# Keeping the residual of a small transformer block with features on the rows, accumulated in one PSUM bank

### What is the reference?

```python
# per batch element: x (64, 256), ctx (1601, 256); 16 heads of 16, 4 kv heads, 8 experts
x = x + cross_attention(layernorm(x), ctx)          # Wq, Wk, Wv, Wo with biases
def attn(h):                                        # causal, 64 tokens
    h = h + global_latent_attn(rmsnorm(h, norm1_w), ...)   # k, v over a 64-wide latent
    h = h + local_gqa_attn(rmsnorm(h, norm2_w), ...)       # both: rope, qk-norm, softmax, @ wo
    return h
x = x + attn(layernorm(x))                          # the inner h starts as layernorm(x)
def ffn(h):                                         # top-1 of 8 experts
    probs = softmax(h @ router_w.T + router_b)
    e = argmax(probs)
    return (h @ expert_w[e].T + expert_b[e]) * max(probs)
x = x + ffn(layernorm(x))
```

### What was edited?

The residual is held with features on the rows (`x1_t`, `a1_t`, `x2_t`: 128 partitions, two groups of 64 tokens). The projections take the weights as the stationary operand and the attention output as the moving one, so their result comes out in that layout, and the residual itself is accumulated in one PSUM bank (`x_ps`): `project_x` puts the centred input there, `project_out` adds the cross attention, and both layers' outputs are added by further matmuls. `turn_rows` and `keep_turned` go; VectorE copies the bank once (layer 1, experts) or adds `a_t` (layer 2). The sum of squares of a token is now a matmul of the squared residual with a column of ones, in token halves (`sum_squares`), and one more matmul with a square of ones gives it on every row for `a_scale`. The means are separate matmuls of one column (`add_mean`), and their sum is added at the very end. The bias `bv` is added to `o_n`, so `project_bias` goes. Item B moves from in front of score step 13 to behind the sum of step 13. The masks of both layers are written ahead of layer 1; fillers are fewer or elsewhere. The key and query scale precedes the token scale on ScalarE. In the experts' stage, VectorE waits for `mean_full` ahead of the router's softmax, the residual goes into the fold by two matmuls with the identity, and ScalarE scales the third expert in place of the fourth.

```diff
-          ("P", 9), ("S", 11), ("S", 12), ("A", 7), ("P", 10), ("P", 11), ("A", 8), ("A", 9), ("B",), ("S", 13), ("A", 10),
-          ("A", 11), ("A", 12), ("A", 13), ("P", 12), ("P", 13)]
+          ("P", 9), ("S", 11), ("S", 12), ("A", 7), ("P", 10), ("P", 11), ("A", 8), ("A", 9), ("S", 13), ("A", 10),
+          ("A", 11), ("A", 12), ("A", 13), ("B",), ("P", 12), ("P", 13)]
...
+        x1_t, a_t, a1_t, x2_t = (sb(n, [P, DC, NQ]) for n in ("x1_t", "a_t", "a1_t", "x2_t"))
+        squared = sb("squared", [P, DC, NQ])
...
+        x_ps, mean_ps = bank[0][:, 0:P], bank[0][0:NQ, P:P + 1]
+        qk_ps, sl_ps = bank[1], banks[:, 4:8]
+        v_ps = [bank[4][:, 4 * NQ + i * GL * DH:4 * NQ + (i + 1) * GL * DH] for i in range(2)]
+        ss_ps = [bank[5][:, 4 * NQ + i:4 * NQ + i + 1] for i in range(2)]
+        a_ps, ss2_ps = bank[6][:, 4 * NQ:5 * NQ], bank[3][:, 0:1]
         ol_ps = bank[3][:, 0:REP * 2 * VW].rearrange("p (h f) -> p h f", h=REP)
-        att_ps, ot_ps, kt_ps = bank[1], bank[2][:, P:2 * P], bank[2][:, 2 * P:4 * P]
+        att_ps, q_turn_ps, ot_ps, kt_ps = bank[1][:, 0:P], bank[1][:, 2 * P:3 * P], bank[2][:, P:2 * P], bank[2][:, 2 * P:4 * P]
...
             pool.wait_ge(a_scaled, 1)
-            pool.wait_ge(src_ready, 1)
-            pool.tensor_scalar(a[:], x1[:], a_scale[:], None, ALU.mult).then_inc(a_ready, 1)
-            pool.wait_ge(means_ready, 2)
-            pool.wait_ge(src_ready, 2)
-            pool.tensor_scalar(x1a[:], a1[:], mean_sum[:, 1:2], None, ALU.subtract).then_inc(pool_step, 1)
-            pool.wait_ge(pool_step, 2)
-            pool.tensor_tensor(x1a[:], x1a[:], x1[:], ALU.add).then_inc(x1a_ready, 1)
-            pool.wait_ge(means_ready, 3)
-            pool.wait_ge(src_ready, 3)
-            pool.tensor_scalar(x2[:], x2c[:], mean_sum[:, 2:3], None, ALU.add).then_inc(x2_ready, 1)
+            pool.wait_ge(ht_ready, 1)
+            pool.tensor_tensor(a_t[:], x1_t[:], a_scale[:].unsqueeze(1).to_broadcast([P, DC, NQ]), ALU.mult).then_inc(a_ready, 1)
...
-            def project_bias():
-                pe.wait_ge(bias_ready, 1)
-                pe.wait_ge(o_ready, 1)
-                for i, part in enumerate((bv_wo_hi, bv_wo_lo)):
-                    pe.matmul(out_ps[:, 0:DM + 1], ones[:], part[:], start=False, stop=True, skip_group_check=True)
+            halves = [slice(f * NQ, (f + 1) * NQ) for f in range(2)]
+            def project_x():
+                pe.wait_ge(xbo_centred, 1)
+                pe.wait_ge(p_ready, 2 * LAST_OF[0] + 2)
+                for f in range(DC):
+                    pe.matmul(x_ps[:, f * NQ:(f + 1) * NQ], x_bo[0:NQ, f * P:(f + 1) * P], ident[0:NQ, 0:NQ], start=(f == 0),
+                              stop=True, skip_group_check=True)
             def project_out(c):
                 pe.wait_ge(o_ready, c + 1)
-                for f in range(2):
-                    ins = pe.matmul(out_ps[f * NQ:(f + 1) * NQ, 0:DM], o_n[:, c, :], wo[:, c, :],
+                pe.wait_ge(wo_centred, 1)
+                for f in range(DC):
+                    ins = pe.matmul(x_ps[:, f * NQ:(f + 1) * NQ], wo[:, c, f * P:(f + 1) * P], o_n[:, c, :],
                                     start=False, stop=True, skip_group_check=True)
                 if c == DC - 1:
                     ins.then_inc(out_full, 1)
+            def mask_scores(i):
+                pe.matmul(sl_ps[:, i, 0:4 * NQ], ident_b[:], mask_b[:].unsqueeze(1).to_broadcast([P, 4, NQ]),
+                          start=True, stop=True, skip_group_check=True)
+            def add_mean(mean_at, src):
+                for e in range(2):
+                    ins = pe.matmul(mean_ps, src(e), wo_mean[:, mean_at, e:e + 1], start=False, stop=True, skip_group_check=True)
+                return ins
+            def sum_squares(out, start):
+                for c in range(DC):
+                    for tok in halves:
+                        ins = pe.matmul(out[tok], squared[:, c], ones[:, 0:1].bitcast(F32), start=(start and c == 0), stop=True,
+                                        skip_group_check=True)
+                return ins
             def combine_up():
                 pe.wait_ge(down_loaded, 16)
@@ -656,50 +679,56 @@
                 elif item[0] == "C":
                     combine_up()
                 else:
-                    project_bias()
+                    project_x()
                     project_out(0)
-            halves = [slice(f * NQ, (f + 1) * NQ) for f in range(2)]
             pe.wait_ge(small_ready, 2)
             pe.wait_ge(late_loaded, 16)
+            pe.wait_ge(p_ready, 2 * LAST_OF[2] + 2)
+            mask_scores(0)
+            mask_scores(1)
             keep_clock(2)
             project_out(1)
-            def turn_rows(n, src):
-                keep_clock(2)
-                pe.wait_ge(src_ready, n)
-                for c in range(DC):
-                    ins = pe.transpose(turn_ps[:, c * NQ:(c + 1) * NQ], src[0:NQ, c * P:(c + 1) * P], ident[0:NQ, 0:NQ])
-                ins.then_inc(h_full, 1)
+            mask_scores(2)
+            mask_scores(3)
             for L in range(2):
                 n = L + 1
-                turn_rows(n, (x1, a1)[L])
+                src = (x1_t, a1_t)[L]
+                sl = sl_ps[:, :, L * 2 * NQ:(L + 1) * 2 * NQ]
                 pe.wait_ge(wlat_ready, 2 if L == 0 else 4)
-                keep_clock(1)
                 pe.wait_ge(ht_ready, n)
-                for at, out, full in ((slice(0, QKH), qk_ps, qk_full), (slice(QKH, QKV), v_ps, v_lat_full)):
-                    for e in range(DC):
-                        for f, tok in enumerate(halves):
-                            ins = pe.matmul(out[tok, 0:at.stop - at.start], h_t[:, e, :], w_lat[L][:, e, f, at],
-                                            start=(e == 0), stop=(e == DC - 1))
-                    ins.then_inc(full, 1)
-                if L:
-                    pe.wait_ge(el_ready, 2)
-                for i in range(2 * GL):
-                    pe.matmul(sl_ps[:, i, :], ident_b[:], mask_b[:].unsqueeze(1).to_broadcast([P, 2, NQ]),
-                              start=True, stop=True)
-                keep_clock(6)
+                for e in range(DC):
+                    for f, tok in enumerate(halves):
+                        ins = pe.matmul(qk_ps[tok, 0:QKH], src[:, e, :], w_lat[L][:, e, f, 0:QKH],
+                                        start=(e == 0), stop=(e == DC - 1))
+                ins.then_inc(qk_full, 1)
+                pe.wait_ge(squared_ready, n)
+                sum_squares(ss_ps[L], False).then_inc(ss_full, 1)
+                for e in range(DC):
+                    for f, tok in enumerate(halves):
+                        ins = pe.matmul(v_ps[L][tok], src[:, e, :], w_lat[L][:, e, f, QKH:QKV],
+                                        start=False, stop=True, skip_group_check=True)
+                ins.then_inc(v_lat_full, 1)
+                if L == 0:
+                    for c in range(DC):
+                        ins = pe.matmul(a_ps, ones[:].bitcast(F32), squared[:, c], start=False, stop=True, skip_group_check=True)
+                    ins.then_inc(a_full, 1)
+                    keep_clock(2)
+                else:
+                    pe.wait_ge(wo_centred, 2)
+                    for e in range(2):
+                        for f in range(DC):
+                            pe.matmul(x_ps[:, f * NQ:(f + 1) * NQ], wo_lat_c[:, e, f * P:(f + 1) * P], ol_t[:, e * NQ:(e + 1) * NQ],
+                                      start=False, stop=True, skip_group_check=True)
                 pe.wait_ge(kn_ready, n)
-                pe.wait_ge(vone_ready, n)
                 pe.transpose(kt_ps[:, 0:P], kn[:].rearrange("p a g d -> p (a g d)"), ident)
                 pe.wait_ge(qn_ready, n)
                 q_turn = qn[:].rearrange("p h d -> p (h d)")
                 pe.transpose(kt_ps[:, P:2 * P], q_turn[:, 0:P], ident).then_inc(k_turned, 1)
-                pe.transpose(turn_ps[:, P:2 * P], q_turn[:, P:2 * P], ident).then_inc(q_turned, 1)
+                pe.transpose(q_turn_ps, q_turn[:, P:2 * P], ident).then_inc(q_turned, 1)
                 keep_clock(2)
                 pe.wait_ge(qt_ready, n)
                 pe.wait_ge(kt_ready, n)
@@ -708,7 +737,7 @@
                         i = GL * r + g
                         at = slice(32 * i, 32 * i + DH)
                         for tok in halves:
-                            ins = pe.matmul(sl_ps[tok, i, :], kq_t[at, tok], q_t[at, :, tok],
+                            ins = pe.matmul(sl[tok, i, :], kq_t[at, tok], q_t[at, :, tok],
                                             start=False, stop=True, skip_group_check=True)
                     ins.then_inc(sl_full, 1)
                 keep_clock(1)
@@ -722,45 +751,60 @@
                         ins = pe.matmul(ol_ps[:, 2 * g + r], e_s[:, GL * r + g, :], v_one[:, g].rearrange("p f d -> p (f d)"),
                                         start=True, stop=True)
```

(205 more changed lines are left out.)

9 lines of the change are left out of this document (4 added, 5 removed).

### What did one profiled run look like?

The page is one execution under the profiler, slowest core; times in us unless marked ns, Lnnn a source line. Parts: engine busy times, 40 slices in busy tenths (PEclk is TensorE's granted clock), DMA queues, the critical chain, the costliest instruction groups (busy, mean ns, idle before and its releaser), DMA issues.

```text
span 92.2 us, 2474 instructions; the slowest of 8 cores (90.7 to 92.2 us)
## 1 busy us (share of the span) xinstructions
PE 82.5 (89%) x1032; PEld 57.5 (62%) x1032; DVE 51.0 (55%) x107; ACT 39.8 (43%) x94; POOL 32.5 (35%) x54
## 2 busy tenths in 40 slices
PE   5999578979999999999998999979989998999970
PEld 1375347748888887997867989644444363545420
DVE  0347175777667505697779999263612352235810
ACT  5147197942332266628208556205641363123020
POOL 7000000399995009686607995000400330012000
PEclk9999999999999999999999999999999999999997
DMA  2979899999730000000000000000000000000001
GB/s 22 315 175 241 274 322 299 235 241 328 249 142 0 0 0 7 0 0 7 0 7 7 4 7 0 7 0 0 7 0 0 0 0 0 7 0 0 0 0 28
DMA packets 3099, 6.76 MB, mean 73 GB/s; under 512 B 328, under 2 KB 1936, under 8 KB 2960
## 3 DMA queue, kind: packets, MB, share of 16 engines
q1 hardware_dynamic: 3088, 6.60, 26.0%
HBM read 6.53 MB, written 0.07 MB: 72 GB/s over the span
## 4 chain that ended last, share of the span: by engine, by line
PE 62%; DVE 15%; DMA 9%; ACT 6%; issue 3%; SPq 2%; DVEq 0%
PE banks L477 11%; DMA raw<-ctx_dram 9%; PE banks L563 8%; PE banks L577 5%; PE banks L413 4%; PE banks L750 4%; PE banks L599 4%; DVE maxima L965 4%; PE banks L559 4%; PE banks L733 2%; PE banks L722 2%; PE banks L529 2%; PE banks L516 2%; PE banks L686 2%; PE banks L463 2%
## 5 line engine op out<-in xcount | busy, mean ns | idle before, releaser
L393 POOL TENSOR_TENSOR p_sum<-probs 128x256 f32<-128x256 f32 x22 | 15.9, 753 | 12.9 <-ACT probs L845 11.1
L965 DVE TENSOR_REDUCE maxima<-banks 128x2 f32<-128x896 f32 (+4 forms) x11 | 15.1, 1369 | 7.8 <-PE banks L529 5.2
L845 ACT ACTIVATE probs<-banks 128x512 f32<-128x512 f32 (+1 forms) x28 | 13.7, 571 | 12.7 <-PE banks L563 12.7
L413 PE MATMUL banks<-ident_b 128*128 128x512 bf16 x39 | 11.3, 382 | 0.0
L563 PE MATMUL banks<-qb_hi,k_lo 64*128 64x256 f32 (+1 forms) x52 | 8.0, 277 | 0.0
L563 PE MATMUL banks<-qb_lo,k_hi 64*128 64x256 f32 (+1 forms) x52 | 8.0, 277 | 0.0
L563 PE MATMUL banks<-qb_hi,k_hi 64*128 64x256 f32 (+1 forms) x52 | 8.0, 276 | 0.0
L577 PE MATMUL banks<-probs,v 128*32 128x128 f32 (+1 forms) x208 | 7.5, 276 | 0.4 <-ACT probs L845 0.2
L477 PE MATMUL banks<-wv_hi,ctx_hi 128*128 128x256 f32 (+1 forms) x26 | 7.8, 300 | 0.0
L808 ACT ACTIVATE v<-banks 128x512 f32<-128x512 f32 (+1 forms) x7 | 4.0, 568 | 8.0 <-PE banks L477 7.9
L477 PE MATMUL banks<-wv_lo,ctx_hi 128*128 128x256 f32 (+1 forms) x26 | 7.3, 282 | 0.0
(11 more groups left out here) (178 smaller groups left out, 162.7 us busy)
## 6 DMA issues: line engine op xcount, KB each, us to landing
ew<-expert_w_dram SPq DMA_DIRECT2D x1, 2048.0 KB, 15.1
raw<-ctx_dram SPq DMA_DIRECT2D x1, 450.0 KB, 9.0
raw<-ctx_dram SPq DMA_DIRECT2D x2, 224.0 KB, 4.8
raw<-ctx_dram SPq DMA_DIRECT2D x1, 448.0 KB, 8.1
lqkv<-l_wqkv_dram SPq DMA_DIRECT2D x1, 384.0 KB, 9.1
with_wk<-with_wk_dram SPq DMA_DIRECT2D x1, 263.5 KB, 2.9
raw<-ctx_dram SPq DMA_DIRECT2D x1, 256.0 KB, 3.2
wq<-wq_dram SPq DMA_DIRECT2D x1, 256.0 KB, 8.3
```

The lines of the kernel that those rows point to most:

```text
L393: pool.tensor_tensor(p_sum[n // 2 % PS][w][:], at[:, 0], at[:, 1], ALU.add).then_inc(psum_ready, 1)
L413: pe.matmul(idle, what[:], what[:].unsqueeze(1).to_broadcast([P, 4, P]), start=True, stop=True)
L845: act.activation(probs[s % PR][w][0:r, 0:n].rearrange("p t m -> p (t m)"), s_banks(s)[w][0:r, 0:n * 2 * P], ACT.Exp, scale=DH ** -0.5).the ...
L965: dve.tensor_reduce(out, src[:, :, 0:at.stop - at.start], AX.X, ALU.max).then_inc(m_taken, 1)
```

### How long did it take before?

| what | value |
|---|---|
| median of 3 timed runs (lowest to highest) | 101.14 us (93.76 to 101.67) |
| the profiled execution's own time | 93.97 us |
| its span, slowest core | 92.2 us |
| busy: PE / DVE / ACT / POOL | 89% / 55% / 43% / 35% of the span |
| chain of waits by engine | PE 62%, DVE 15%, DMA 9%, ACT 6% |
| `o_n` of the second half written (L991) | 61.98 us |
| `h_t` of layer 1, layer 2, experts written (L1082) | 63.87, 73.50, 83.07 us |
| last 24 value matmuls of the cross attention (L577) | 60.12 us, 0.84 us long |
| `lg` started (L1135) / its weights `wgt_s` written (L1146) | 83.94 / 85.92 us |
| last fold matmul ended, output addition (L763, L1160) | 89.20 us, 0.42 us long |

### Faster or slower?

Slower: a run takes 7.4% more time than it did.

The changed kernel is slower: 100.41 us (median of four runs, 100.08 to 100.74), 1.074 times the kernel before (95% interval 1.060 to 1.087). The forecast was 91.8 us. The table before has a median of 101.14 us because two of the first four executions of that kernel, 101.14 and 101.67 us, were in a slower state of the chip, which the interval leaves out. Of 14 later executions of the kernel before, 13 took 93.2 to 93.8 us and one 96.1.

A forecast was written before the change was run, and what follows sets the result against it. TensorE was taken to bound the end of the cross attention, and behind it a chain hopping between engines. 0.3 + 2.9 - 1.2 = 2.0 us off 93.8 us gave 91.8 us, within 90.6 to 93.3.

The forecast's parts named there:

- the strongest way to the other side: Small layers: with fewer fillers TensorE's granted clock, 0.99 to 1.0, drops and everything gained there is lost: 95 us; slower 0.08.
- End of the cross attention: Before step 13: last sum ends about 1.0 us earlier, but some 0.9 us lands ahead of last value matmuls; 0.3 gained.
- Handovers of the residual: Three handovers, to layer 1, layer 2 and experts: transposes, fillers and copies go, about 0.2 us given back; 2.9 us gained.
- Experts' stage: Experts: router's softmax starts about 2.0 us behind first router matmul instead of 0.45, TensorE gets more work; 1.2 us lost.
- the two reasons given: Experts: VectorE waits for the mean ahead of the softmax; TensorE gets about 1.0 us more matmuls before the fold's end.

### Why was the prediction wrong?

**Main cause.** The change cut the filler matmuls of the small layers and the experts from 39 to 16, and TensorE's granted clock fell to half: 30 of 32 core executions had a mean clock of 0.963 or less, and in the profiled execution it was 0.50 on seven of the eight cores from layer 1 (between 67 and 71 us) to the middle of the experts. Shown from both sides: nine fillers put back into the changed kernel gave 92.18 us instead of 100.41, with a mean clock of 0.995 or more everywhere; the same cuts in the kernel before, its layout untouched, gave 100.74 us (one execution, all eight cores below 0.93) instead of 93.5. On the slowest core the stretch from layer 1's projection to the output took 33.7 us at the lowered clock (62.40 to 96.05), and 25.2 us on a core with the full clock in the changed kernel with six fillers put back: 8.5 us. The page "TensorE: Matmul & The Clock Gate" of the Trainium skill, Part 1, says that the clock has two levels, 1.2 and 2.4 GHz, and that the engine's recent activity selects them; the traces agree, with stretches at 0.50 and at 1.00 and nothing lasting between.

**The step that failed.** The prediction's sum had no term for the fillers that the change cut. It took them as work that goes from the chain, and put what they do for the clock at nothing, without a row or a reason. It did name the right mechanism as the strongest way to the other side (fewer fillers, the clock of 0.99 to 1.0 drops in the small layers), but with 8 chances in 100 and at 95 us. The price was far too small: 95 us is little more than the loss of the gain, and the measured loss is 7 us on 93.5. What it left out is that a lowered clock lasts: 20 to 24 us on seven of eight cores, over a chain that is mostly TensorE's. The trace of before had the clock at 0.50 only behind its last matmul, so the price had to be an estimate, of up to twice the time for what is TensorE's. The runs then gave nearly that: the attention's projection took 1.10 us at full clock and 1.91 at half, two fillers 0.43 and 0.85. Nor was the risk to be seen in large gaps: on the slowest core TensorE was never idle for more than 0.51 us at a time in layer 1 before the clock fell.

**The sum at full clock was nearly right.** Forecast: 2.0 us gained. It is compared here on core 1, in the kernel before and in the changed kernel with six fillers put back, where that core kept the clock. The milestones of the chain of waits are (start, us, what) the last group of sums that stands in the same place in both (L599), the normalized attention output `o_n`, the projections of layer 1 and layer 2, the router, and the output addition; before:

```profile
56.15 0.45 PE banks L599 x32
...
60.93 0.24 DVE o_n L991
...
63.11 0.79 PE banks L686 x8
...
72.75 0.79 PE banks L686 x8
...
82.70 0.34 PE banks L742 x8
...
88.52 0.41 DVE raw L1160
```

and with the change at full clock:

```profile
55.62 0.45 PE banks L599 x32
...
60.37 0.30 DVE o_n L1043
...
61.84 0.78 PE banks L702 x8
...
70.73 0.78 PE banks L702 x8
...
79.52 0.36 PE banks L783 x8
...
86.54 0.48 DVE raw L1192
```

| stretch | before | change at full clock | gained | forecast |
|---|---|---|---|---|
| last shared group of sums to `o_n` | 4.57 us | 4.60 us | 0.0 | 0.3 |
| `o_n` to layer 1's projection | 1.94 | 1.17 | 0.8 | 1.0 |
| layer 1's projection to layer 2's | 9.64 | 8.89 | 0.75 | 0.7 |
| layer 2's projection to the router | 9.95 | 8.79 | 1.2 | 1.2 |
| router to the output's end | 6.23 | 7.50 | -1.3 | -1.2 |

That sums to 1.4 us. Timed, with nine fillers put back, the gain was 1.5% or 1.5 us (93.65 against 92.18).

- *End of the cross attention, 0.3 us forecast:* nothing. Taking the first half of the output projection, 1.0 us, away from in front of the last score step brought the last sum forward, but its new form took 1.18 us (0.59 and 0.59) ahead of the last value matmuls, not the 0.9 estimated, and gave all of it back.
- *Handovers of the residual, 2.9 us forecast:* 2.7 us. Right in mechanism: transposes, fillers and a copy left the chain; the turned projection costs the same, 1.10 against 1.11 us. The handover to layer 1 gained 0.2 us less than forecast; a gap of 0.14 us in which nothing shown is waited for stands ahead of its projection, where it was 0.04.
- *Experts' stage, 1.2 us lost:* 1.3 us, but of the two reasons given only one carries it. The softmax did start 1.9 us behind the router instead of 0.45, for the wait on the mean; with that wait taken out it started 0.6 us earlier, the transpose behind it gained 0.17 us, and no faster kernel resulted (92.59 against 92.18 us). TensorE's own additional work, the other reason, makes most of it: sums of squares 0.34 us, the mean 0.12, and the residual's identity matmuls 0.58 us.

**What stays open.** Single cores kept the clock where others lost it, with the same program and the same input sizes (2 of 32 core executions of the changed kernel, 29 of 32 with six fillers back), and no run shows why. Nor is it shown which of the last three fillers made the remaining three core executions safe. The two kernels made from the kernel before by cutting fillers ran once each; the unchanged kernel beside them had a mean clock of 0.99 or more in 111 of 112 core executions. Two of the first four executions of the unchanged kernel took 101.1 and 101.7 us; no list of their cores was kept, so it isn't known whether they lost the clock in the same way.

### What carries over to other kernels?

A filler matmul in a wait is not idle work to be tidied up: before cutting it, compare TensorE's idle times in each stage with those of the kernel that holds its clock, price the case where the clock falls at half clock over the whole tail, and look at all cores of several executions, as the slowest decides. When a layout change shortens a chain, keep the fillers of the waits that remain, and cut them in a separate step. And in a stage where TensorE works in order, taking a wait off VectorE gains nothing until TensorE reaches the dependent instruction earlier.

### What was not expected of the hardware?

- On the slowest core the clock fell behind a stretch with TensorE busy 3.24 of 4 us and with no gap over 0.51 us. With nine fillers put back it was 3.88 of 4 us (core 7), and no core fell. But the stretch alone doesn't decide: with 3.30 of 4 us one core of the changed kernel kept the clock through layer 1, and with 2.74 of 4 us one core of the kernel before, with six fillers ahead of the key transposes cut to two in layer 1 and to none in layer 2, never lost it while it had work.
- Behind the fall it stayed at 0.50 for 20 to 24 us on seven cores, though PE was shown as busy in nearly all of that time; that busy time is partly the slower matmuls themselves. In the kernel before with that one cut, it was back after 3 to 7 us.
- At half clock a group with 128-column weights and few moving columns slowed too: 1.10 to 1.91 us for eight instructions of 64 moving columns.
